# A state-space scan whose block 0 is finished by one VectorE operation instead of two, with its exponential taken last in its own group

## What was changed

Block 0 of a group gets one VectorE operation, `last_step`, in place of two: the product of its decay and the state that comes back, without the addition of its input. To make up for the input left out, the first 32 columns of `half32` are doubled, so that the B*C term that is added to block 0 counts twice. `last_step` waits for the exponential of block 0, which ScalarE now takes after the three exponentials of the next group instead of before them, and TensorE's `spread_delta` for it moves to the beginning of its own group. The softplus takes four VectorE operations instead of six, and ScalarE's part gains one. The products in `p_misc` move to other slots: the copies of B and C, which filled groups 6 and 7, are laid over groups 3, 5, 6 and 7.

```diff
-        DSTEPS = 5
+        DSTEPS, SOFT = 3, 6
...
-        CPER = 16
-
-        BOTH = {3: 10, 2: 13, 1: 15, 0: 16}
-
-        USED = {3: 7, 2: 10, 1: 13, 0: 16}
+        CPER = 15
+
+
+        USED = {3: 7, 2: 10, 1: 13}
         BOTH = {3: 9, 2: 12, 1: 15}
         EXP_ORDER = (3, 2, 1, 0)
 
-        BY_PE = (0,)
+        COPY_B = ((6, 2), (6, 3), (6, 4), (7, 1))
+        COPY_C = ((3, 4), (5, 4), (7, 2), (7, 4))
         D8 = 8
         KEPT = 16 * (BLKS + BY_DMA)
...
                     misc_use(T, gi, 1)
+                    if gi > 0 or not T.first:
+                        pe.wait_ge(delta_ok, T.at(1, 1))
+                        spread_delta(T, b, gi, gi, 0)
                     if gi > 0:
                         gather_y(T, b, gi - 1, gi - 1)
                     elif not T.first:
...
-                    if gi == 7 and not T.last:
-                        pe.wait_ge(delta_ok, T.at(1, 2))
-                    if gi < 7 or not T.last:
-                        spread_delta(T, b if gi < 7 else nb, (gi + 1) % GROUPS, gi + 1, 0)
...
-                    fn(sp_u[:], sp_u[:], ACT.Square, scale=-0.5, bias=logc[:, 5:6]).then_inc(soft_act, 1)
+                    fn(sp_u[:], sp_u[:], ACT.Square, scale=-RISE, bias=logc[:, 5:6]).then_inc(soft_act, 1)
+                    after(4)
+                    fn(sp_u[:], sp_u[:], ACT.Identity, bias=logc[:, 6:7]).then_inc(soft_act, 1)
...
-                if q in BY_PE:
-                    act.wait_ge(delta_mm, T.at(len(BY_PE) * GROUPS, len(BY_PE) * more + BY_PE.index(q) + 1))
+                if q == 0:
+                    act.wait_ge(delta_mm, T.at(GROUPS, more + 1))
                 else:
                     act.wait_ge(delta_in if q > 1 else delta1_in, T.at(16 * GROUPS, 16 * more + 16))
                     if not lead:
 
                         act.wait_ge(chain, T.at(CPER * GROUPS, CPER * (more - 1) + USED[q]))
-                src = dec[:, q, :] if q in BY_PE else delta_s[:, q - 1, :]
-                fn(dec[:, q, :], src, ACT.Exp, scale=a_neg[:, gi:gi + 1]).then_inc(exp_done, 1)
+                src = delta_s[:, q - 1, :] if q else dec[:, q, :]
+                fn(dec[:, q, :], src, ACT.Exp, scale=a_neg[:, gi:gi + 1]).then_inc(exp_done if q else exp0_done, 1)
 
...
                 for gi in range(GROUPS):
-                    for slot in (0, 1, 2):
-                        misc_use(T, t, gi, slot)
+                    ahead = gi < 7 or not T.last
+                    misc_use(T, t, gi, 1)
+                    if ahead:
+                        exps(T, (gi + 1) % GROUPS, gi + 1, 3)
+                    misc_use(T, t, gi, 2)
+                    if ahead:
+                        exps(T, (gi + 1) % GROUPS, gi + 1, 2)
+                        exps(T, (gi + 1) % GROUPS, gi + 1, 1)
                     if gi or not T.first:
                         exps(T, gi, gi, 0)
-                    if gi < 7 or not T.last:
-                        exps(T, (gi + 1) % GROUPS, gi + 1, 3)
-                    misc_use(T, t, gi, 3)
-                    if gi < 7 or not T.last:
-                        exps(T, (gi + 1) % GROUPS, gi + 1, 2)
-                        exps(T, (gi + 1) % GROUPS, gi + 1, 1)
-                    misc_use(T, t, gi, 4)
+                    for slot in (3, 4):
+                        misc_use(T, t, gi, slot)
...
-                    dve.wait_ge(soft_act, T.at(5, 5 * more + 5))
-                    nc.vector.tensor_scalar(sp_e[:], sp_e[:], SMALL, None, ALU.min).then_inc(soft_vec, 1)
+                    dve.wait_ge(soft_act, T.at(SOFT, SOFT * more + SOFT))
+                    stt(out=sp_u[:], in0=sp_e[:], scalar=SMALL, in1=sp_u[:],
+                        op0=ALU.min, op1=ALU.mult).then_inc(soft_vec, 1)
                 if n == 1:
-                    stt(out=sp_u[:], in0=sp_u[:], scalar=7.0 / 18, in1=sp_e[:],
-                        op0=ALU.add, op1=ALU.mult).then_inc(soft_vec, 1)
-                if n == 2:
                     stt(out=delta[:, buf, :, :], in0=delta[:, buf, :, :], scalar=0.0, in1=du[:, buf, :, :],
                         op0=ALU.max, op1=ALU.add).then_inc(soft_vec, 1)
+                if n == 2:
+                    stt(out=delta[:, buf, :, :], in0=delta[:, buf, :, :], scalar=logc[:, 2:3], in1=sp_u[:],
+                        op0=ALU.subtract, op1=ALU.add).then_inc(soft_vec, 1)
                 if n == 3:
-                    stt(out=sp_u[:], in0=sp_u[:], scalar=1.0, in1=sp_e[:],
-                        op0=ALU.subtract, op1=ALU.mult).then_inc(soft_vec, 1)
-                if n == 4:
-                    stt(out=delta[:, buf, :, :], in0=delta[:, buf, :, :], scalar=logc[:, 2:3], in1=sp_u[:],
-                        op0=ALU.subtract, op1=ALU.subtract).then_inc(soft_vec, 1)
-                if n == 5:
                     tt(du[:, buf, :, :], delta[:, buf, :, :], u[:, buf, :, :], ALU.mult).then_inc(delta_ok, 1)
 
             def tile_stats(T, t):
 
...
-            def outer_block(T, gi, more):
+            def last_step(T, gi, more):
 
                 at = (gi - 1) % GROUPS
-                dve.wait_ge(chain, T.at(CPER * GROUPS, CPER * more))
-                tt(S[:, at % 2, 0, :], moved[:, (at + 7) % 2, :], g[:, at % 2, 0, :], ALU.add).then_inc(outer, 1)
+                dve.wait_ge(exp0_done, T.at(GROUPS, more))
+                tt(S[:, at % 2, 0, :], dec[:, 0, :], Y[:, 0, :], ALU.mult).then_inc(outer, 1)
...
-                        k.after(-1)
+                        k.after(-3)
                     m = k.step(tt(f[1], a[1], x[0], ALU.mult))
                     if gi or not T.first:
-                        outer_block(T, gi, gi)
+                        k.after(0)
+                        last_step(T, gi, gi)
                     k.after(m)
...
-                    k.after(m)
-                    dve.wait_ge(exp_done, T.at(BLKS * GROUPS, BLKS * gi + BLKS))
-                    assert k.step(tt(f[7], a[0], y0, ALU.mult)) == USED[0]
...
+    d["half32"][:, 0:32] *= 2
```

More of the change, by code:

```diff
@@ L1 @@
+import math
 import concourse.bass as bass
@@ L81, in two_layer_program @@
         eps = sb("eps", [P, 1])
-        logc = sb("logc", [P, 6])
+        RISE, MID, REST = math.sqrt(0.3275552771), -0.7631784827, 0.8092182177
+        logc = sb("logc", [P, 7])
         arena = sb("arena", [P, ARENA])
@@ L172, in two_layer_program @@
         exp_done = sem("exp_done")
+        exp0_done = sem("exp0_done")
         g_done = sem("g_done")
@@ L363, in first_spreads @@
                     spread_du(0, 1, half)
-                sp.wait_ge(exp_done, T.at(BLKS * GROUPS, 2))
+                sp.wait_ge(exp_done, T.at(3 * GROUPS, 2))
                 spread_delta(0, 1)
-                sp.wait_ge(exp_done, T.at(BLKS * GROUPS, 3))
+                sp.wait_ge(exp_done, T.at(3 * GROUPS, 3))
                 spread_delta1(0, 1)
@@ L372, in tile_steps @@
                     if gi == 0 and not (isinstance(t, int) and t >= TILES - 2):
-                        sp.wait_ge(misc_full, T.at(PER, (2 * PER if T.first else PER + 8) + LEAD))
+                        sp.wait_ge(misc_full, T.at(PER, (2 * PER if T.first else PER + 10) + LEAD))
                         load(image, t + 2, T.buf)
@@ L384, in tile_steps @@
                             keep_both(nb)
-                        sp.wait_ge(exp_done, T.at(BLKS * GROUPS, BLKS * gi + BLKS + (3 if turn else 2)))
+                        sp.wait_ge(exp_done, T.at(3 * GROUPS, 3 * gi + 3 + (3 if turn else 2)))
                         spread_delta(*to)
@@ L389, in tile_steps @@
                         else:
-                            sp.wait_ge(exp_done, T.at(BLKS * GROUPS, BLKS * gi + BLKS + 3))
+                            sp.wait_ge(exp_done, T.at(3 * GROUPS, 3 * gi + 6))
                         spread_delta1(*to)
@@ L460, in tile_steps @@
                     if gi < 7 or not T.last:
-                        products(T, (gi + 1) % GROUPS, gi + 1, LEAD + 12 if gi == 7 else None)
+                        products(T, (gi + 1) % GROUPS, gi + 1, LEAD + 14 if gi == 7 else None)
                     for q in (3, 2, 1):
@@ L522, in spread_delta @@
                 if not lead:
-                    pe.wait_ge(chain, T.at(CPER * GROUPS, CPER * (more - 1) + USED[q]))
+                    pe.wait_ge(outer, T.at(GROUPS, more))
                 mm(dec[:, q, :], w_spread[QS[q], gi % GPH, :], delta[QS[q], buf, gi // GPH, :],
@@ L549, in misc_use @@
                 nb = 1 - T.buf
-                if (gi, slot) == (1, 3) and not T.first:
+                if (gi, slot) == (1, 4) and not T.first:
                     outputs(T)
@@ L553, in misc_use @@
                     return
-                if (gi, slot) == (0, 3):
+                if (gi, slot) == (0, 2):
                     pe.wait_ge(x_in[nb], T.at(8, 16 if nb else 24))
-                if (gi, slot) in ((0, 3), (0, 4)):
-                    inner(T, nb, slot - 3)
-                if (gi, slot) == (2, 1):
+                if (gi, slot) in ((0, 2), (0, 4)):
```

(84 more changed lines are left out.)

2 lines of the change are left out of this document (1 added, 1 removed).

## The program it belongs to

```python
xs = jnp.concatenate([xp, xp[:, ::-1]], axis=0)          # forwards and backwards
...
delta = jax.nn.softplus(dts + b_dt)
def step(hst, inp):
    d_t, u_t, B_t, C_t = inp
    dA = jnp.exp(d_t[:, :, None] * A)
    hst = dA * hst + (d_t * u_t)[:, :, None] * B_t[:, None, :]
    y_t = jnp.einsum('bdn,bn->bd', hst, C_t)
    return (hst, y_t)
...
y = y1 + y2[:, ::-1]
```

## The kernel as it stood

| what | before |
|---|---|
| device time, median of 3 runs | 9572.61 us |
| the profiled execution's own time | 9580.26 us |
| its span in the profile | 9578.5 us |
| DVE (VectorE) busy | 7592.3 us, 79% |
| POOL (GpSimd) busy | 5306.8 us, 55% |
| PE (TensorE) busy | 7040.4 us, 74% |
| ACT (ScalarE) busy | 3213.0 us, 34% |
| 2400 to 4240 us (the second image's scan): DVE / POOL / ACT busy | 1673.19 / 1324.73 / 693.83 us of 1840 |
| 4240 to 4790 us (its layer 1): DVE / POOL busy | 224.73 / 0.00 us of 550 |

### Its profile

The page is one execution under the profiler, slowest core; times in us unless marked ns, Lnnn a source line. Parts: engine busy times, 40 slices in busy tenths (PEclk is TensorE's granted clock), DMA queues, the critical chain, the costliest instruction groups (busy, mean ns, idle before and its releaser), DMA issues. The chain is left out here.

```text
span 9578.5 us, 79532 instructions
## 1 busy us (share of the span) xinstructions
PE 7040.4 (74%) x14768; PEld 2263.9 (24%) x14768; DVE 7592.3 (79%) x11580; ACT 3213.0 (34%) x4647; POOL 5306.8 (55%) x4102
## 2 busy tenths in 40 slices
PE   6666666799666666679966666667996666666899
PEld 1111111244111111124411111113441111111344
DVE  6999999842799999984279999998427999999841
ACT  3333433212433433321243343332124334333222
POOL 5778778100578778810058787881006887888000
PEclk6666666899666666689966666668996666666899
DMA  4555555100455555510045555551005555555000
GB/s 133 154 153 151 148 157 153 53 8 16 126 155 153 153 151 154 151 49 8 16 130 157 153 151 154 153 153 42 8 16 138 155 153 148 156 154 152 34 8 18
DMA packets 363788, 1071.60 MB, mean 112 GB/s; under 512 B 43056, under 2 KB 61880, under 8 KB 361400
## 3 DMA queue, kind: packets, MB, share of 16 engines
q1 hardware_dynamic: 363448, 1068.36, 40.8%
HBM read 992.69 MB, written 75.50 MB: 112 GB/s over the span
## 5 line engine op out<-in xcount | busy, mean ns | idle before, releaser
L451 POOL TENSOR_TENSOR arena<-arena 128x512 f32<-128x512 f32 x2048 | 2741.9, 1370 | 2224.7 <-DMA arena<-scr 2211.4
L442 POOL TENSOR_TENSOR arena<-arena 128x512 f32<-128x512 f32 x2048 | 2597.1, 1268 | 1359.3 <-DVE arena L1223 463.5
L524 PE MATMUL p_six<-arena,w_spread 32*128 32x512 f32 x1024 | 968.4, 1043 | 1717.3 <-DVE p_six L1302 1714.0
L892 ACT ACTIVATE p_six<-arena,a_neg 128x512 f32<-128x512 f32 x1536 | 1032.2, 689 | 1472.8 <-DVE p_six L1267 688.8
L543 PE MATMUL p_y<-arena,gather 128*32 128x512 f32 x4096 | 894.0, 940 | 176.5 <-POOL arena L442 175.6
L524 PEld LDWEIGHTS p_six<-arena,w_spread 32*128 32x128 f32 x1024 | 230.8, 279 | 2157.6 <-DVE p_six L1302 2142.0
L874 ACT ACTIVATE arena<-p_misc 128x512 f32<-128x512 f32 x512 | 305.6, 597 | 1156.1 <-PE p_misc L518 907.4
L1464 DVE TENSOR_TENSOR arena<-arena,img 128x512 f32<-128x512 f32 x64 | 44.1, 693 | 735.8 <-ACT arena L1052 735.8
L518 PE MATMUL p_misc<-arena,copy_b 32*128 32x512 f32 x512 | 517.9, 1112 | 124.1 <-ACT arena L874 118.8
L518 PE MATMUL p_misc<-arena,copy_c 32*128 32x512 f32 x512 | 527.5, 1131 | 107.0 <-ACT arena L874 106.6
L1241 DVE TENSOR_TENSOR p_six<-p_six,arena 128x512 f32<-128x512 f32 x512 | 355.6, 695 | 279.9 <-ACT p_six L892 155.5
(11 more groups left out here) (164 smaller groups left out, 12539.5 us busy)
## 6 DMA issues: line engine op xcount, KB each, us to landing
arena<-scr SPq DMA_DIRECT2D x1536, 512.0 KB, 4.7
arena<-scr SPq DMA_DIRECT2D x512, 256.0 KB, 4.9
scr<-arena SPq DMA_DIRECT2D x448, 128.0 KB, 3.6
xt<-in_x_pair SPq DMA_DIRECT2D x64, 256.0 KB, 4.8
arena<-in_x SPq DMA_DIRECT2D x4, 4096.0 KB, 12.5
out<-arena SPq DMA_DIRECT2D x32, 512.0 KB, 2.7
wx<-in_block SPq DMA_DIRECT2D x8, 1920.0 KB, 8.6
c_dsc<-in_dsc SPq DMA_DIRECT2D x1, 768.0 KB
```

The lines of the kernel that those rows point to most:

```text
L442: nc.gpsimd.tensor_tensor(S[:, gi % 2, q, :], S[:, gi % 2, q, :], crep[:, buf, q, :], ALU.mult).then_inc(w_ready, 1)
L451: nc.gpsimd.tensor_tensor(g[:, gi % 2, q, :], du_s[:, q, :], brep[:, q, :], ALU.mult).then_inc(g_done, 1)
L524: mm(dec[:, q, :], w_spread[QS[q], gi % GPH, :], delta[QS[q], buf, gi // GPH, :], start=True, stop=True).then_inc(delta_mm, 1)
L892: fn(dec[:, q, :], src, ACT.Exp, scale=a_neg[:, gi:gi + 1]).then_inc(exp_done, 1)
```

## Measured

New time over old: 0.9596, so faster.

The changed kernel takes 9190.69 us (median of 4 runs, 9185.57 to 9195.50) beside 9576.63 us for the kernel before on the same chip. The ratio is 0.9596, with a 95% interval of 0.9579 to 0.9613: 4.0% less, 386 us. The profiled execution took 9190.16 us and its span is 9188.3 us.

The account below looks back on a forecast made before the run. VectorE was taken to set the time in layer 0's scan: 307 us for the operation plus 142 us of softplus make 449 us, less 20 us is 429 us, hence 9144 us; predicted 9140 us, range 9060 to 9210 us.

Parts of the forecast that it names:

- The dropped operation: In each of 512 groups of layer 0's scan, one VectorE operation goes, 0.60 us from start to start: 307 us saved.
- The softplus: In 60 tiles, VectorE operations of 1685 ns and 683 ns go from a group, 2.37 us a tile: 142 us saved.
- off the path: ScalarE's additional softplus operation was taken to lie outside the path that sets the time, with no cost counted.
- the deduction of 20 us: Taken off the gain for groups waiting on ScalarE's late exponential and tight GpSimd handovers, net of idle time new slots save.
- handovers to GpSimd that become tight: Ordinary groups shrink to about 10.7 us while GpSimd works 10.35 us in each; some handovers get tight, within 20 us deducted.
- The late exponential: Block 0's exponential ends 2.1 us after line 1290, `last_step` could start at 2.5 us; some groups wait, within 20 us deducted.
- The slots: New places of the `p_misc` products may save idle time, counted only inside the net 20 us deduction, without their own size.
- The way to a slower kernel: Middle-slot products delay ScalarE; late exponential costs 1 us in each of 512 groups: 9656 us; chance of slower 0.03.

## Afterwards

### Why the prediction was right, and where its sum was off

The main cause is the one forecast: VectorE sets the time of the scan, and the change takes operations away from it. A group with no wait in it went from 11.22 to 10.62 us, 0.60 us for each of 512 groups, about 307 us of the 386 us that were gained. Putting the dropped addition back alone, at another place of the chain, cost 259 us (9450.0 against 9190.7 us).

- **The dropped operation.** It was sized at 0.60 us from start to start and not at the 0.69 us that it takes, 307 us in all. That was right: the end of the groups lost 292.8 us, with the waits that it contains a little larger.
- **The softplus.** It was sized at 142 us from the durations of the two operations that go. From start to start VectorE's softplus work fell by 157.7 us: about 133 us for the two (2.21 us a tile), and the rest because the first and the last that are left got shorter from start to start (from 1.61 to 1.40 and from 1.82 to 1.60 us), with another place beside GpSimd's operations. But with the softplus alone changed the kernel gained 91 us only, because ScalarE's additional operation of 1.15 us, called off the path, delays the exponentials of the next group: the group before the softplus grew from 11.27 to 12.14 us. Within the whole change the softplus is worth 129 us.
- **What was mis-sized: the deduction of 20 us for ScalarE's late exponential and for handovers to GpSimd that become tight.** The time measured is 9190.7 us against 9140 us forecast, within the range. From start to start the gain of 386 us is 292.8 us at the end of the groups and 157.7 us of softplus, less 65 us where 20 had been taken off. Of these 65 us, 55.7 are a wait that the forecast didn't have: VectorE's first softplus operation waits for ScalarE's logarithm in every tile, mostly 0.84 us. The additional operation, the late exponential and a copy of C now stand ahead of the logarithm; without any one of them the wait gets shorter (from 105.4 us in all to 80.1, 70.6 and 74.3 us). So the step that ScalarE's additional operation is off the path was wrong as well. With the softplus operation no longer waiting for a logarithm that it doesn't read, the kernel took 9126.1 us, 65 us less. That the sum came as near as it did is in part luck: it had 14 us too much for the dropped operation and 16 us too little for the softplus, and the slots' gain of 80 us and the late exponential's cost of 43 us weren't sized.
- **Why that wait is dear.** It isn't the idle time itself. Where the logarithm came earlier and the idle time fell to about 0.3 us, the softplus group kept its length (17.73 and 17.75 against 17.76 us). There, too, a product of GpSimd had started before VectorE's operation, which ended 1.08 to 1.09 us behind it. With the wait moved, VectorE's operation starts 0.06 us ahead of GpSimd's, takes 1.22 us instead of 1.48 to 2.06, and the group takes 16.56 us. So the forecast was right to fear a handover to GpSimd, but it was a matter of which engine starts first in one place of a tile. VectorE's direct waits for GpSimd stayed at 77 us.
- **The late exponential.** The fear was that `last_step` would wait for it. It never did: in all 508 groups that have it as their second operation, `last_step` started 0.601 to 0.609 us behind the first. Nevertheless the late place cost 43 us (9148.2 us with the exponential first again), because it stands ahead of small products that pass one by one through `p_misc`, and some of these stand ahead of the exponentials that the next group starts with (group 7 took 11.36 us instead of 10.81 in most tiles). A part of the 43 us lies in group 1, where TensorE's clock rises 1.1 us later; why wasn't tried.
- **The slots.** The forecast let them count for next to nothing. With the copies back in groups 6 and 7 the changed kernel took 9270.8 us, so laying them over the groups is worth 80 us. In the trace this is hidden: the idle time at the starts of groups is nearly the same before and after (155.5 and 158.8 us for exponentials). My reading is that shorter groups leave ScalarE less time and the slots gave back about what that took; the order of magnitude fits the 74 us of idle time that came back with the old slots.
- **The way to a slower kernel**, a wait of 1 us or more in each of 512 groups, didn't occur. Waits of that size, for other exponentials than the late one, stand at the end of group 1 (1.4 us in the mean) and, in 20 tiles only, at the end of group 7.

The parts don't add up exactly: 259 us for the operation, 129 for the softplus, 80 for the slots and -43 for the late exponential make 425 us, where 386 were measured. Each was measured with the rest of the change in place, and what one frees another partly uses, such as the 91 and 129 us of the softplus.

### What to carry to other kernels

When an operation is removed from the engine that sets the time, size it by the distance from its start to the next start, and then look for every place where that engine meets the others: in a shorter period a transfer of work that had 0.2 us to spare becomes a wait, and that wait can decide which of two engines goes first. An operation added to an engine that is 34% busy isn't free if it stands in one queue with what the next period starts with. And wait for an input where it is first read: here a wait put one operation too early cost 65 us.

### What the runs showed of the hardware

- Two VectorE operations of 128x512 whose busy times are 0.69 us start 0.60 us apart if the second doesn't need the first, and 0.72 us if it does. An independent operation put between two dependent ones therefore cost 0.47 us and not 0.60 (groups of 11.10 against 10.62 us).
- A VectorE operation and a GpSimd operation with both inputs in `arena` finished one behind the other wherever they met in the softplus group. A VectorE operation of 128x1024 that started while one of GpSimd ran ended 1.08 us behind GpSimd's end, whether it then took 1.48, 1.69, 1.90 or 2.06 us; with GpSimd idle, at the start of an image, it took 1.22 to 1.29 us. A GpSimd operation of 128x512 that started during one of these ended 1.13 us behind it, and took 2.25 us in place of 1.27. Busy time in the profile therefore holds time in which an engine stood behind the other.
- The same product of 128x1024 (L1192, after L1193) took 1.90 us before and 1.68 us after. In both traces it ended 1.08 us behind the GpSimd operation that ran when it started; only its start had moved.
- The table load ahead of the logarithm took 1.28 us, and the next activation started 0.02 us behind it. The Trainium skill, "ScalarE: Activation LUTs", What ACT_TABLE_LOAD costs, gives about 1283 ns for the load, which this trace bears out, and a drain of about 1380 ns besides, which doesn't show here: from the end of the copy to the start of the logarithm are 1.31 us.
- TensorE's granted clock rose from 0.50 to full speed inside group 1 in all 52 tiles counted; with ScalarE's order changed alone it rose 6.46 us behind the group's start instead of 7.60 us in the mean, and a chain of the same matmuls ended 0.55 us sooner in the mean.
